# Gated delta rule decoder layer: norm of y ahead of its transposition, head products summed in PSUM, float16 copy on GpSimd

### What does this kernel compute?

```python
qkv = x @ Wqkv;  z = x @ Wz
mixed = _causal_conv_silu(qkv, conv_w, seq_idx)      # 4 taps
q, k, v = split(mixed);  q = l2norm(q) * DK**-0.5;  k = l2norm(k)
def step(S, inp):                                     # per token, per value head
    S = S * exp(g_t)
    delta = (v_t - k_t S) * b_t
    S = S + outer(k_t, delta)
    return S, q_t S
_, o = jax.lax.scan(step, S0, xs)
y = o * silu(z)
y = y * rsqrt(mean(y * y, axis=-1) + 1e-6) * norm_w   # over the 128 values of a head
return y.reshape(L, HV * DV) @ Wout                   # added to x
```

### Which lines change?

The norm's factor rs is multiplied into y on GpSimd (step YN), after SS and ahead of the transposition YT; before, YT followed O directly and the factor was applied when the projected product was added to acc. The output projection of a sequence is one job in place of two: for each chunk the two heads' matmuls accumulate in PSUM, and one plain addition of 512 columns goes to acc. The float16 copy of A moves from ScalarE to GpSimd. The decay of K1 is one VectorE instruction for both heads. The table of places is new (120 places in place of 130).

```diff
-STEPS = (... ("CO", 1), "O", "YT", "SS"])
-ALL = 130
+STEPS = (... ("CO", 1), "O", "SS", "YN", "YT"])
+ALL = 120
 JOBS = [
...
-    (("N", 0, 0), 1, [8, 31, 18, 12]),
-    (("N", 0, 1), 1, [24, 82, 55, 28]),
-    (("N", 1, 0), 1, [14, 50, 29, 26]),
-    (("N", 1, 1), 1, [27, 105, 62, 30]),
-    (("K0", 0, 0), 1, [23, 58, 108, 97, 101]),
-    (("K0", 1, 0), 0, [0, 1, 6, 8, 10]),
-    (("K0", 2, 0), 0, [1, 4, 39, 35, 37]),
-    (("K0", 3, 0), 0, [6, 19, 49, 49, 52]),
+    (("N", 0, 0), 1, [11, 40, 19, 16]),
+    (("N", 0, 1), 1, [31, 97, 54, 34]),
+    (("N", 1, 0), 1, [15, 57, 28, 32]),
+    (("N", 1, 1), 1, [33, 104, 60, 38]),
+    (("K0", 0, 0), 1, [29, 57, 107, 89, 90]),
+    (("K0", 1, 0), 0, [0, 1, 8, 6, 7]),
+    (("K0", 2, 0), 0, [1, 3, 35, 36, 40]),
+    (("K0", 3, 0), 0, [10, 23, 51, 45, 47]),
...
-    "K1": [("product", "pe", 0), ("decay", "dve", 1), ("diagonal", "pool", 1), ("float16", "act", 2)],
+    "K1": [("product", "pe", 0), ("decay", "dve", 1), ("diagonal", "pool", 1), ("float16", "pool", 2)],
-    "O": [("project", "pe", 1), ("add0", "dve", 1), ("add1", "dve", 2)],
+    "O": [("project", "pe", 1), ("add", "dve", 1)],
...
+                def half_copy(b, r, m, i):                                  # GpSimd
+                    pool.wait_ge(diag_done[b], i * 2 + 2)
+                    if not first(i):
+                        pool.wait_ge(pe_step[b], pe_at(("CO", 1), i - 1))
+                    apart(pool)
+                    nc.gpsimd.tensor_copy(Ah[b][:, :, 0, :], AP0[b][:, :, 0, 0:P]).then_inc(ah_done[b], 1)
+                    nc.gpsimd.tensor_copy(Ah[b][:, :, 1, :], AP1[b][:, :, 0, :]).then_inc(ah_done[b], 1)
...
+                    elif st == "YN":                                        # GpSimd
+                        pool.wait_ge(pool_step[b], pool_at("SS", i))
+                        whole = y[b][:, :, :, :].rearrange("p a c t -> p (a c) t")
+                        nc.gpsimd.tensor_tensor(
+                            whole, whole, rs[b][:, :].rearrange("p (u o) -> p u o", o=1).to_broadcast((P, 4, P)),
+                            ALU.mult).then_inc(pool_step[b], 1)
...
-                        h, at = int(name[3]), acc[:, 2 * t + hf, :]         # VectorE, job O
-                        if h == 0:
-                            dve.wait_ge(pj_full[r], m + 1)
-                            dve.wait_ge(pool_step[t], pool_at("SS", i))
-                        else:
-                            dve.wait_ge(acc_chain[t], i * 2 + hf + 1)
-                        nc.vector.scalar_tensor_tensor(at, PJ[r][:, h * D:(h + 1) * D], rs[t][:, 2 * h + hf:2 * h + hf + 1],
-                                                       at, ALU.mult, ALU.add).then_inc(
-                            pj_free[r] if h else acc_chain[t], 1)
+                        dve.wait_ge(pj_full[r], m + 1)
+                        nc.vector.tensor_tensor(
+                            acc[:, 2 * t:2 * t + 2, :], PJ[r][:, :].rearrange("p (c d) -> p c d", c=2),
+                            acc[:, 2 * t:2 * t + 2, :], ALU.add).then_inc(pj_free[r], 1)
...
-                        tok = (2 * t + hf) * P                              # TensorE, job O
-                        for h in range(2):
-                            last = nc.tensor.matmul(PJ[r][:, h * D:(h + 1) * D], yT[:, h, tok:tok + P],
-                                                    wO[:, h, :], start=True, stop=True)
+                        for c in range(2):
+                            tok = (2 * t + c) * P
+                            for h in range(2):
+                                last = nc.tensor.matmul(PJ[r][:, c * D:(c + 1) * D], yT[:, h, tok:tok + P],
+                                                        wO[:, h, :], start=(h == 0), stop=(h == 1))
...
-                        pe.wait_ge(dve_step[b], dve_at("O", i))             # TensorE, step YT
+                        pe.wait_ge(pool_step[b], pool_at("YN", i))
```

```diff
 C (eight jobs), place of the Silu on ScalarE
-    10, 42, 21, 54, 34, 65, 50, 75
+    8, 36, 18, 50, 45, 62, 63, 71
 Z (four jobs), place of the Silu on ScalarE
-    33, 26, 0, 7
+    41, 0, 11, 15
```

More of the change, by code:

```diff
@@ L36 @@
 STEPS = (["T0"] + [x for n in range(1, LEVELS) for x in (("AT", n), ("TZ", n))]
-         + [("W0", 0), ("AW", 0), ("CO", 0), ("X", 1), ("W0", 1), ("AW", 1), ("CO", 1), "O", "YT", "SS"])
-ALL = 130
+         + [("W0", 0), ("AW", 0), ("CO", 0), ("X", 1), ("W0", 1), ("AW", 1), ("CO", 1), "O", "SS", "YN", "YT"])
+ALL = 120
 JOBS = [
[41 rows of a table removed]
[37 rows of a table added]
 ]
@@ L83 @@
     "pe": [
[4 rows of a table removed]
[4 rows of a table added]
     ],
     "act": [
[4 rows of a table removed]
[4 rows of a table added]
     ],
     "dve": [
[4 rows of a table removed]
[4 rows of a table added]
     ],
     "pool": [
[L102 to L105, removed]
+        [3, 35, 36, 37],
+        [12, 122, 125, 126],
+        [27, 137, 139, 141],
+        [30, 140, 144, 145],
     ],
 }
-LOADS = [("A", 1, 0), ("A", 0, 1), ("Z", 0, 2), ("A", 2, 3), ("A", 3, 4), ("G", 0, 5), ("O", 0, 136)]
+LOADS = [("A", 0, 0), ("A", 1, 1), ("A", 3, 2), ("A", 2, 3), ("G", 0, 4), ("Z", 0, 6), ("O", 0, 125)]
 STAGES = {
@@ L131 @@
 Z_JOBS = [("Z", b, 0) for b in range(B)]
-O_JOBS = [("O", b, c) for b in range(B) for c in range(2)]
+O_JOBS = [("O", b, 0) for b in range(B)]
 PREPARE = {b: [(kind, b, 0) for kind in ("K0", "K1", "V")] for b in range(B)}
-ENDS = {"pe": [st for st in STEPS if st != "SS"],
+ENDS = {"pe": [st for st in STEPS if st not in ("SS", "YN")],
         "act": [st for st in STEPS if st[0] in ("TZ", "W0") or st == "YT"],
         "dve": [st for st in STEPS if st in ("T0", "O", "SS") or st[0] in ("AT", "AW", "CO", "X")],
-        "pool": ["T0", "O", "SS"]}
+        "pool": ["T0", "O", "SS", "YN"]}
 SX_JOBS = [("SX", k, half) for half in range(2) for k in range(2)]
@@ L147 @@
 Z_LAST = min(ahead for (kind, _, _), ahead, _ in JOBS if kind == "Z")
+O_LAST = -1
 BEHIND = sum(ahead < 0 and first_pe(job) is not None for job, ahead, _ in JOBS)
@@ L309, in build @@
         bcur_done = sem("bcur_done")
-        acc_chain = [sem(f"acc_chain{b}") for b in range(B)]
         gm_done, e_done = two("gm_done"), two("e_done")
@@ L407, in build @@
                         "AW": ("pe", "dve"), "CO": ("pe", "dve"), "X": ("pe", "dve"), "O": ("pe", "dve", "pool"),
-                        "YT": ("pe", "act"), "SS": ("dve", "pool", "pool")}
+                        "YT": ("pe", "act"), "SS": ("dve", "pool", "pool"), "YN": ("pool",)}
             for engine in own_ends[name]:
@@ L496, in load @@
                     else:
-                        for b in range(B):
-                            sp.wait_ge(acc_chain[b], (i + 1) * 2)
+                        r, m = bank(max(turn for (n, late), turn in TURN[part].items() if JOBS[n][0][0] == "O"
+                                        and JOBS[n][1] == O_LAST and not late), body)
+                        sp.wait_ge(pj_full[r], m + 1)
                         apart(sp)
@@ L551, in stage @@
                     elif kind == "K1":
-                        unit_diagonal(t, r, m, i)
+                        (unit_diagonal if name == "diagonal" else half_copy)(t, r, m, i)
                 def masked_decays(b, i):
@@ L689, in stage @@
                             "p (a c t) -> p a c t", a=2, c=2)[:, :, 0, :]).then_inc(r_done[t], 1)
[L690 to L697, removed]
                     elif name == "full":
@@ L700, in stage @@
                             act.wait_ge(pe_step[t], pe_at("YT", i - 1))
-                            act.wait_ge(pool_step[t], pool_at("O", i - 1))
                         nc.scalar.copy(R[t][:, :, :, :].rearrange("p a c t -> p (a c t)"), PJ[r][:, :]).then_inc(
@@ L745, in step @@
                         act.wait_ge(pe_step[b], pe_at(st, i))
-                        if not first(i):
-                            act.wait_ge(acc_chain[b], i * 2)
-                        else:
+                        if first(i):
                             act.wait_ge(G_out, 16)
@@ L867, in stage @@
                     elif kind == "O":
-                        h, at = int(name[3]), acc[:, 2 * t + hf, :]
-                        if h == 0:
-                            dve.wait_ge(pj_full[r], m + 1)
-                            dve.wait_ge(pool_step[t], pool_at("SS", i))
-                        else:
-                            dve.wait_ge(acc_chain[t], i * 2 + hf + 1)
-                        nc.vector.scalar_tensor_tensor(at, PJ[r][:, h * D:(h + 1) * D], rs[t][:, 2 * h + hf:2 * h + hf + 1],
-                                                       at, ALU.mult, ALU.add).then_inc(
-                            pj_free[r] if h else acc_chain[t], 1)
+                        dve.wait_ge(pj_full[r], m + 1)
+                        nc.vector.tensor_tensor(
+                            acc[:, 2 * t:2 * t + 2, :], PJ[r][:, :].rearrange("p (c d) -> p c d", c=2),
```

(10 more changed lines are left out.)

### What does the profiler show before the change?

One profiled execution on the slowest core, in us unless ns is written; L12 is line 12 of the kernel. 1 busy time (PEld: TensorE's weight loads), 2 busy tenths in 40 slices (PEclk: granted clock), 3 DMA queues, 4 the chain that ended last, 5 costly groups with the idle time before them and its releaser, 6 DMA issues. The chain is left out here.

```text
span 1282.3 us, 31891 instructions
## 1 busy us (share of the span) xinstructions
PE 1204.2 (94%) x10716; PEld 991.3 (77%) x10716; DVE 1025.1 (80%) x2233; ACT 977.9 (76%) x1807; POOL 685.9 (53%) x805
## 2 busy tenths in 40 slices
PE   5569999999999999999999999999999968989996
PEld 3246888888888888888888888888888857778885
DVE  5548898999999999999898989999998855553335
ACT  3659998999998999998999999999989623244432
POOL 1254666656666566565756666666665321035552
PEclk9779999999999999999999999999999998979999
DMA  3110102010101011110202020101010002011100
GB/s 98 46 44 15 51 8 62 18 49 16 49 16 49 16 49 29 37 49 16 66 0 66 0 66 16 49 16 49 16 49 9 2 10 82 1 50 50 49 0 33
DMA packets 52764, 44.87 MB, mean 35 GB/s; under 512 B 14288, under 2 KB 48336, under 8 KB 52720
## 3 DMA queue, kind: packets, MB, share of 16 engines
q1 hardware_dynamic: 51744, 44.20, 11.6%
q10 hardware_dynamic: 976, 0.10, 0.1%
HBM read 43.11 MB, written 1.18 MB: 35 GB/s over the span
## 5 line engine op out<-in xcount | busy, mean ns | idle before, releaser
L909 DVE SCALAR_TENSOR_TENSOR cv<-PJ,cw,cv 128x510 f32<-128x510 f32 (+2 forms) x384 | 284.3, 741 | 14.2 <-ACT cv L635 10.4
L726 ACT CAST both<-PS 128x512 f16<-128x512 f32 x320 | 185.5, 585 | 30.0 <-PE PS L1084 29.4
L926 DVE TENSOR_TENSOR Zn<-PS,lev 128x256 f16<-128x256 f32 x384 | 155.4, 419 | 36.9 <-PE PS L1073 35.4
L544 POOL TENSOR_TENSOR sq<-KQ 128x512 f32<-128x512 f32 x64 | 66.6, 1040 | 166.9 <-ACT ln L670 85.1
L889 DVE TENSOR_TENSOR AP<-PJ,Ex 128x512 f32<-128x512 f32 (+1 forms) x256 | 130.8, 548 | 15.8 <-PE PJ L1035 13.5
L1049 PE MATMUL PJ<-wO,yT 128*128 128x256 f32 x512 | 137.6, 393 | 0.0
L1084 PE MATMUL PS<-both,Zn 128*128 128x64 f16 x1536 | 129.9, 193 | 0.2 <-DVE Zn L926 0.2
L876 DVE SCALAR_TENSOR_TENSOR acc<-PJ,rs,acc 128x256 f32<-128x256 f32 x256 | 121.8, 477 | 2.7 <-PE PJ L1049 0.6
L1082 PE MATMUL PS<-Zn,both 128*128 128x64 f16 x1280 | 114.3, 193 | 6.2 <-POOL both L588 4.5
L1084 PEld LDWEIGHTS PS<-both,Zn 128*128 128x128 f16 x1536 | 101.1, 98 | 21.6 <-issue 13.7
L1073 PEld LDWEIGHTS PS<-both,Ah 128*128 128x128 f16 x1536 | 79.8, 98 | 47.8 <-issue 27.0
(11 more groups left out here) (198 smaller groups left out, 3582.0 us busy)
## 6 DMA issues: line engine op xcount, KB each, us to landing
Gb<-g_rows SPq DMA_DIRECT2D x32, 512.0 KB, 4.5
wA<-in_L_attn_Wqkv SPq DMA_DIRECT2D x64, 128.0 KB, 2.2
wZ<-in_L_attn_Wz SPq DMA_DIRECT2D x16, 256.0 KB, 2.7
wO<-in_L_attn_Wout SPq DMA_DIRECT2D x16, 256.0 KB, 2.7
wg<-in_L_ffn_Wg SPq DMA_DIRECT2D x8, 256.0 KB, 2.8
wu<-in_L_ffn_Wu SPq DMA_DIRECT2D x8, 256.0 KB, 3.1
wd<-in_L_ffn_Wd SPq DMA_DIRECT2D x8, 256.0 KB, 2.7
acc<-in_x SPq DMA_DIRECT2D x2, 512.0 KB, 5.6
```

The lines of the kernel that those rows point to most:

```text
L726: nc.scalar.copy(new_columns(both[b], st[1]), PS[b][:, :].rearrange("p (x b w) -> p x b w", x=2, w=1 << st[1])).then_inc(act_step[b], 1)
L909: nc.vector.scalar_tensor_tensor(cv[hf][:, :, s:S], src, cw[:, t, TAPS - 1 - s:TAPS - s], cv[hf][:, :, s:S], ALU.mult, ALU.add).then_inc(p ...
L926: nc.vector.tensor_tensor(parted(Zn[:, b, n - 1, :, :], n, 0), packed(PS[b][:, 0:4 * H], n), mask.to_broadcast((P, 4, H >> n, 1 << n)), AL ...
```

### How fast was the old version?

| | |
|---|---|
| time, median of 3 | 1282.61 us |
| the profiled execution's own time | 1284.13 us |
| its span | 1282.3 us |
| TensorE matmul busy | 1204.2 us (94%) |
| TensorE weight load busy | 991.3 us (77%) |
| VectorE busy | 1025.1 us (80%) |
| ScalarE busy | 977.9 us (76%) |
| GpSimd busy | 685.9 us (53%) |
| mean granted TensorE clock | 0.973 of full speed |

### What happened to the run time?

Run time stayed within half a per cent, up by 0.5%.

The change makes the kernel slower: 1290.53 us, median of 7 runs (1286.82 to 1292.43), against 1284.08 us before, median of 7 (1281.2 to 1290.73); the ratio is 1.005, with a 95% interval of 1.0029 to 1.0071. The profiled executions have spans of 1290.0 us and 1282.3 us, 7.7 us apart; that of the kernel after is one of its longer ones (1292.05 us).

What follows compares the result with a forecast made beforehand. TensorE's own work was taken to stay, so only its gaps of 2 to 3 us a pass could be won in the loop: 23 us gained, about 3 us back in the last pass, 1262 us, 8 times in 10 between 1238 and 1284.

Steps and rivals of the forecast that it cites:

- half of the gaps are recovered, 1.5 us in each of about 15 passes: Key-head loop: TensorE gaps of 2 to 3 us a pass, half won back as VectorE and ScalarE gain slack, 23 us.
- the last pass has a longer chain, about 3 us back: Last pass of the loop: norm, its multiplication and the transposition stand in a row, giving back about 3 us.
- GpSimd late in each pass, 0.5 us more: Rival, loop: GpSimd late with float16 copy and norm, TensorE waits 0.5 us more a pass; 1293 us with tail; slower 0.17.

### Why was the prediction wrong: a small gain in the loop, a larger loss behind it?

The change was forecast at 1262 us, a gain of 20 us, and cost 6.5 us. The main cause of the measured outcome is the norm's serial place behind the loop's last pass: with the multiplication left out of the last pass alone, the kernel after took 1279.71 us in place of 1290.53 us, and the kernel before, given the serial norm for a single sequence of its last pass, took 1289.87 us in place of 1282.82 us. The drain, the end of the last pass with no next pass to fill its waits, is counted here from the start of the last sequence's inversion to the last addition to acc; "the last y" is VectorE's last addition that forms y, from which the norm is computed. The sum between the two profiled executions:

| kernel after against the kernel before | us |
|---|---|
| loop: start of the last inversion (1002.8 against 1011.1 us) | -8.3 |
| from there to the last y (40.0 against 33.6 us) | +6.4 |
| from the last y to the end of the last addition (14.7 against 8.0 us) | +6.7 |
| the first expert's products, at a lower clock (7.76 against 4.91 us) | +2.9 |
| span | +7.7 |

Of the distance between forecast and measurement, the loop and the stretch behind it have about equal shares: some 22.5 us were forecast from the loop and 8.3 were won, and 3 us were forecast for the last pass where the drain grew by 13.1 us. The sign comes from the drain.

- *The work moved as forecast, in kind.* A pass has 6 table loads in place of 8, the plain addition takes 684 ns, GpSimd's multiplication 1040 ns and its copy 400 ns. ScalarE lost 5.4 us a pass (410.13 us of 450 at 60.59 us a pass, 373.67 us at 59.99 us), near the 5.9 forecast; VectorE by the same reckoning (417.10 and 396.34 us) 3.3 us, less than the 4.9 forecast, which was added up from means of instructions that overlap (between 530 and 980 us the groups of the kernel before add up to some 477 us, and the engine is busy for 417.10). GpSimd gained 6.8 us a pass (281.47 and 334.95 us of 450), less than the 8 to 11 forecast, as a multiplication takes 1.04 us and not up to 1.28, and it is busy for 74%.
- *The step "half of the gaps are recovered, 1.5 us in each of about 15 passes" was mis-sized.* It was 0.60 us. The gaps of 2 to 3 us a pass were an estimate of which one gap of 0.27 us stands in a row, and 1.5 us is half of its upper end. Both relieved engines have slack now, but with 3.9 us a pass of VectorE's work taken away on top a pass stayed at 59.99 us, while leaving out one of the three products of the projection ahead of the convolution, some 3.6 us of TensorE's work a pass, brought it to 58.27 us. So VectorE does not hold the pass now, and TensorE's work, or the chain of that projection, is worth at least 1.7 us of it. No run took work from ScalarE alone.
- *The step "the last pass has a longer chain, about 3 us back" is the one that failed.* It was too small, as nothing hides this row of instructions there. Square, sum, power and multiplication now stand ahead of the transposition and the products; the old kernel ran the first three beside them and had no such multiplication. These steps take 4.0 us by themselves (1.04, 0.69, 0.23 for epsilon, 1.04 and 1.04). The way from the last y to the last addition grew by 6.7 us. With the norm out of the last pass it was 6.7 us long in place of 14.7; of those 8.0 us, 2.9 are the last 16 output products (6.62 against 3.69 us), and 5.1 the serial wait.
- *The clock was not in the sum at all.* In the drain TensorE waits 2.90 and 1.61 us for the norm; the granted clock is 1.00 in the first wait, 0.53 from its end to the end of the second, and 0.55 in the output products. With the norm left out of the last pass the same products had 1.00. The Trainium skill, "TensorE: Matmul & The Clock Gate", Part 1, says that the clock is halved when the engine has been idle and is full only after sustained activity; the trace agrees in direction, with the fall behind the wait of 2.90 us. The lower clock goes with 2.9 us in the output products (part of the 6.7 in the table) and 2.9 in the experts' first products. In the output products it stands in all four traces that have a serial norm in the last pass and in none of the three without one; but with the serial norm put into the kernel before, the clock fell ahead of the wait, so the wait need not start the fall. For the experts' products it is not shown that the norm has a part in it. The kernel before is at 0.50 there too, from 1055 to 1065 us, in an idle stretch of 8.37 us and behind it, but back at 1.00 when the products begin; and with less work for VectorE the kernel after, with waits for the norm of 2.90 and 1.90 us, had the full clock in these products and took 5.21 us for the output products.
- *The rival "GpSimd late in each pass, 0.5 us more" was wrong too.* A pass became shorter, by 0.60 us, and without the multiplication in any pass it stayed at 59.99 us. That its 1293 us lie near the measured 1290.53 us is luck: its loss was to come from the loop.

What stays open: of the 6.4 us between the last inversion's start and the last y, the run without the norm in the last pass takes back 1.9 us (38.1 us in place of 40.0), near the two waits of TensorE for the norms of earlier sequences, 1.28 and 0.42 us. The other 4.5 us stay without the norm; the new order of places, in which three gate projections stand in the drain where the kernel before has two, may hold them, but no run took that apart. Nor was the order of places changed alone, so its share of the 0.60 us a pass is open, as is what holds a pass at 58.27 us once TensorE has less to do.

### What carries over to other kernels?

A step that a software-pipelined loop hides costs its full length once, behind the last pass, where no other work is left; count the drain as a chain of its own, with its waits between engines, before the saving per pass is multiplied by the passes. An engine that is 90% busy need not hold the pass: here ScalarE and VectorE lost 5.4 and 3.3 us a pass, and the pass lost 0.60. Test that by taking a piece of each engine's work away; 3.9 us less on VectorE moved nothing. Where the norm must come ahead of the transposition, the last pass can be treated apart: leaving the multiplication out there was worth 10.8 us. A correct last pass would still have to apply the factor, in the additions as the kernel before does, and should win less; no run measured it.

### What did the runs show of the hardware that was not expected?

- TensorE's matmul row says nothing of headroom here: it is busy 449.69 and 450.00 us of 450 in the two kernels, while the pass fell by 1%. The Trainium skill, "Perfetto Trace Analysis", section "Identifying the Most-Contended Engine", calls matmul busy time no good measure and points to the weight loads' share; that rose from 372.67 to 382.34 us of 450 (83 to 85%). This agrees in direction with a shorter pass, but the rise is 2.6%, more than the 1% by which the pass fell.
- GpSimd's power of 128 x 4 values takes 1.03 to 1.07 us, as long as its product of 128 x 512 values (1.04 us); an addition on the same 128 x 4 values takes 0.23 us. In a serial chain the power is as dear as the whole multiplication.
- In every trace of this case TensorE's clock falls to 0.50 in the idle stretch ahead of the experts, and how long it stays there differs: some 10 us in the kernel before, 7 us in the run with less work for VectorE, 17 us in the kernel after. It cost time in the experts' first products only where it lasted into them: 2.9 us in the kernel after, and 1.3 us (6.2 against 4.9 us) in the run with less work for TensorE.
